# An attention and mixture-of-experts layer: the last expert's result joined by a one-hot matmul instead of an indirect scatter-add, with the last eight weight chunks read from bf16 copies

**Profiler page.** The page is one execution under the profiler, slowest core; times in us unless marked ns, Lnnn a source line. Parts: engine busy times, 40 slices in busy tenths (PEclk is TensorE's granted clock), DMA queues, the critical chain, the costliest instruction groups (busy, mean ns, idle before and its releaser), DMA issues.

```text
span 2529.5 us, 41571 instructions; the slowest of 8 cores (2505.3 to 2529.5 us)
## 1 busy us (share of the span) xinstructions
PE 2024.5 (80%) x15321; PEld 1447.8 (57%) x15321; DVE 957.1 (38%) x2430; ACT 833.9 (33%) x1107; POOL 212.6 (8%) x294
## 2 busy tenths in 40 slices
PE   4799999999999999988776176767878687678760
PEld 2367777777777777776332055545655465456540
DVE  3545454544444544533254632222222222122117
ACT  4245555554555455566255000000000000000005
POOL 0000000000000000010000021111111111111000
PEclk9899999999999999999888578988989899799885
DMA  6578685858585767699898689999999999999997
GB/s 165 162 92 106 101 109 101 109 101 109 101 109 101 106 96 117 109 125 110 154 221 182 109 102 215 238 225 233 227 236 234 227 232 228 221 237 224 240 254 273
DMA packets 65639, 419.94 MB, mean 166 GB/s; under 512 B 10210, under 2 KB 10756, under 8 KB 37508
## 3 DMA queue, kind: packets, MB, share of 16 engines
q0 software_dynamic: 30528, 243.55, 62.3%
q1 hardware_dynamic: 33552, 173.03, 21.0%
q10 hardware_dynamic: 1364, 0.70, 0.1%
HBM read 589.48 MB, written 156.24 MB: 295 GB/s over the span
## 4 chain that ended last, share of the span: by engine, by line
PE 59%; DMA 19%; DVE 7%; another core or an unknown queue 5%; issue 3%; ACT 3%; DVEq 2%; ACTq 1%; POOLq 1%; POOL 0%; SPq 0%
PE pA L620 18%; DMA s_w1c<-w 13%; PE pS L540 8%; PE pF L574 8%; PE pY L1194 6%; PE pG L1179 5%; PE pV L1179 5%; PE pF L586 4%; DMA s_w2c<-w 2%; DVEq L344 2%; DMA s_xr<-x 1%; PE pF L428 1%; DMA sc_w<-w 1%; DVE s_oh L1119 1%
## 5 line engine op out<-in xcount | busy, mean ns | idle before, releaser
L728 ACT ACTIVATE s_et<-pS,s_bias 128x1024 bf16<-128x1024 f32 x512 | 570.5, 1115 | 472.7 <-PE pS L540 471.0
L620 PE MATMUL pA<-s_v,s_et 128*128 128x257 bf16 x4096 | 547.6, 274 | 17.7 <-DVE s_oc L645 8.0
L620 PEld LDWEIGHTS pA<-s_v,s_et 128*128 128x128 bf16 x4096 | 389.1, 98 | 133.4 <-issue 60.7
L1231 ACT ACTIVATE s_gs<-pG 128x512 bf16<-128x512 f32 x128 | 76.5, 597 | 889.8 <-PE pG L1179 889.8
L1179 PE MATMUL pG<-s_xgT,s_w1c 128*128 128x256 bf16 x2048 | 257.5, 289 | 128.8 <-DMA s_w1c<-w 127.2
L540 PE MATMUL pS<-s_qt,s_kt 128*128 128x256 bf16 x2048 | 308.5, 273 | 0.5 <-ACT s_et L728 0.5
L1179 PEld LDWEIGHTS pG<-s_xgT,s_w1c 128*128 128x128 bf16 x2048 | 211.0, 104 | 167.6 <-issue 133.0
L1194 PE MATMUL pY<-s_w3c,s_hb 128*128 128x512 bf16 x1024 | 257.0, 409 | 34.6 <-DMA s_w3c<-w 34.6
L1263 DVE TENSOR_TENSOR s_hb<-pV,s_gs 128x512 bf16<-128x512 f32 x128 | 88.4, 690 | 482.2 <-PE pV L1179 481.5
L1179 PE MATMUL pV<-s_xgT,s_w2c 128*128 128x256 bf16 x2048 | 241.8, 278 | 28.2 <-DMA s_w2c<-w 28.1
L1179 PEld LDWEIGHTS pV<-s_xgT,s_w2c 128*128 128x128 bf16 x2048 | 203.4, 100 | 71.8 <-issue 34.9
(11 more groups left out here) (222 smaller groups left out, 1583.6 us busy)
## 6 DMA issues: line engine op xcount, KB each, us to landing
sc_w<-w POOLq DMA_DIRECT2D x105, 1024.0 KB, 12.3
s_w1c<-sc_w SPq DMA_DIRECT2D x35, 1024.0 KB, 22.2
s_w2c<-sc_w SPq DMA_DIRECT2D x35, 1024.0 KB, 29.7
s_w3c<-sc_w SPq DMA_DIRECT2D x35, 1024.0 KB, 38.2
s_w1c<-w POOLq DMA_DIRECT2D x29, 1024.0 KB, 49.8
s_w2c<-w POOLq DMA_DIRECT2D x29, 1024.0 KB, 58.1
s_w3c<-w POOLq DMA_DIRECT2D x29, 1024.0 KB, 66.7
s_xstage<-x SPq DMA_DIRECT2D x16, 512.0 KB, 5.3
```

The lines of the kernel that those rows point to most:

```text
L620: ins = t.matmul(pA[qt][:, 0:257], s_et[q % 4][:, i * 256 + qt * 128: i * 256 + qt * 128 + 128], s_v[h % 2][:, kt * 257:(kt + 1) * 257], s ...
L728: s.activation(s_et[q % 4][:], pS[q % 2][:], AF.Exp, bias=s_bias[:, h % 2:h % 2 + 1], scale=SCALING).then_inc(exp_s, 1)
L1231: s.activation(s_gs[c % 2][:, k * 512:(k + 1) * 512], pG[k][:], AF.Silu).then_inc(silu_s, 1)
```

**Starting point.**

| what | value |
| --- | --- |
| median of 3 runs | 2536.09 us (2526.72 to 2618.79) |
| the profiled execution's own time | 2531.07 us |
| span of its slowest core (core 1) | 2529.5 us (cores: 2505.3 to 2529.5) |
| TensorE busy | 2024.5 us, 80% |
| VectorE / ScalarE / GpSimd busy | 957.1 / 833.9 / 212.6 us |
| chain that ended last, by engine | PE 59%, DMA 19%, DVE 7% |
| time from issue to landing, one plain chunk's w1, w2, w3 | 49.8, 58.1, 66.7 us |
| the same for a chunk read from the copies | 22.2, 29.7, 38.2 us |
| TensorE on one chunk, undisturbed at the full granted clock | 3.49 (`pG`) + 3.45 (`pY`) + 3.49 (`pV`) us |

**Computes.**

```
x = x + LN(attn(LN(x)))                  # differential attention, 8 heads; x is 2048 x 1024 per core
h = LN(x)
probs = softmax(silu(h @ rw1) @ rw2 over the experts)          # 16 experts
w, idx = top_k(probs of each expert, 256 tokens); w = w / sum(w)
for e in 16 experts:                     # expert weights are float32, 3 x 1024 x 2048 each
    g = h[idx[e]]                        # 256 tokens
    y = (silu(g @ w1[e]) * (g @ w2[e])) @ w3[e] * w[e]
    acc[idx[e]] += y
out = x + LN(acc)
```

**Change tried.** Five things change.

1. Expert 15 is no longer scattered. VectorE builds, at chunk 57, the transposed one-hot matrix `s_ohT` (its 256 slots against 2048 tokens, bf16), scales the expert's result to bf16 (`s_yb`), and TensorE adds it to each token tile in PSUM: two float32 identity matmuls bring `acc` in, four bf16 matmuls add the one-hot product. Statistics and normalisation then read PSUM (`pN`, two tiles in turn) and no longer SBUF.
2. All 16 `acc` tiles have a buffer of their own and are loaded from chunk 61 on, after scatter 14; before, 12 had one, loaded after scatter 15, and four were loaded late.
3. The `x2` tiles 6 to 11 are loaded after chunk 62 and 12 to 15 after chunk 63 (the last) is done; before, all were issued by the end of chunk 61.
4. There are still 35 copied chunks, but 27 of them are spread over chunks 5 to 55 and the last eight, 56 to 63, are all copies; before, 35 were spread evenly over 5 to 63.
5. GpSimd issues the scatter of expert e in front of the load of chunk 4e+9 instead of 4e+10.

The diff, without the hunks that declare and load the constant `s_itok` and the semaphores:

```diff
@@ -82,6 +84,11 @@
 
 
     sb = nc.alloc_sbuf_tensor
+
+    def sb_at(name, where, shape, dt):
+        nc.sbuf_base = where
+        return nc.alloc_sbuf_tensor(name, shape, dt)
+
     RING, SLOT, TOP = 5, 24576, 229344
     s_identf = sb("s_identf", [128, 128], F32)
     s_iota = sb("s_iota", [128, 256], BF16)
...
@@ -182,27 +189,35 @@
 
     s_smT = sb("s_smT", [128, 256], BF16)
     s_wres = sb("s_wres", [128, 256], F32)
+    s_oh_mark = nc.sbuf_base
     s_oh = sb("s_oh", [128, NT * 256], BF16)
     s_idx = sb("s_idx", [128, 2 * E], mybir.dt.uint32)
     s_idxf = sb("s_idxf", [128, 2 * E], F32)
     s_wcol = sb("s_wcol", [128, 2 * E], F32)
 
+    s_xg_mark = nc.sbuf_base
     s_xg = [sb(f"s_xg{i}", [128, 2 * 1024], BF16) for i in range(2)]
     s_xgT = [sb(f"s_xgT{i}", [128, 2 * 1024], BF16) for i in range(2)]
     s_gs = [sb(f"s_gs{i}", [128, 1024], BF16) for i in range(2)]
     s_hb = [sb(f"s_hb{i}", [128, 1024], BF16) for i in range(2)]
+    s_ye_mark = nc.sbuf_base
     s_ye = [sb(f"s_ye{i}", [128, 2 * 1024], F32) for i in range(2)]
     assert nc.sbuf_base <= TOP - RING * SLOT
 
 
 
-    s_x2f, s_acc = [], []
-    for i in range(NT):
-        nc.sbuf_base = TOP - SLOT * ((0, 3, 4)[i // 6] + 1) + 4096 * (i % 6)
-        s_x2f.append(sb(f"s_x2f{i}", [128, D], F32))
-    for i in range(12):
-        nc.sbuf_base = TOP - SLOT * ((2, 1)[i // 6] + 1) + 4096 * (i % 6)
-        s_acc.append(sb(f"s_acc{i}", [128, D], F32))
+    nc.sbuf_base = base_mark
+    s_itok = sb("s_itok", [128, T], F32)
+    assert nc.sbuf_base <= base_mark + 10 * 1024
+    s_ohT = sb_at("s_ohT", s_oh_mark, [128, 2 * T], BF16)
+    s_yb = sb_at("s_yb", s_xg_mark, [128, 2 * 1024], BF16)
+
+
+    place = (0, 3, 4, 2, 1)
+    home = [TOP - SLOT * (place[k // 6] + 1) + 4096 * (k % 6) for k in range(30)]
+    s_x2f = [sb_at(f"s_x2f{i}", home[i if i < 6 else i + 12], [128, D], F32) for i in range(NT)]
+    s_acc = [sb_at(f"s_acc{i}", home[6 + i] if i < 12 else home[28 + i - 12] if i < 14 else s_ye_mark + 4096 * (i - 14),
+                   [128, D], F32) for i in range(NT)]
 
 
     nc.psum_base = 0
...
@@ -226,6 +241,8 @@
     pG = [nc.alloc_psum_tensor(f"pG{i}", [128, 512], F32) for i in range(2)]
     pV = [nc.alloc_psum_tensor(f"pV{i}", [128, 512], F32) for i in range(2)]
     pY = [nc.alloc_psum_tensor(f"pY{i}", [128, 512], F32) for i in range(4)]
+    nc.psum_base = 0
+    pN = [[nc.alloc_psum_tensor(f"pN{i}{d}", [128, 512], F32) for d in range(2)] for i in range(2)]
     nc.psum_base = 2
     pXG = [nc.alloc_psum_tensor(f"pXG{i}", [128, 1024], BF16) for i in range(2)]
...
@@ -732,7 +750,9 @@
 
 
     NCAST = 35
-    CAST = [RING + ((k + 1) * (E * NDC - RING) - 1) // NCAST for k in range(NCAST)]
+    LAST = 8
+    CAST = [RING + ((k + 1) * (E * NDC - LAST - RING) - 1) // (NCAST - LAST) for k in range(NCAST - LAST)]
+    CAST += range(E * NDC - LAST, E * NDC)
 
     def cast_matrix(g, u):
         n, i = divmod(u, 3)
...
@@ -1103,15 +1123,13 @@
         for u in range(12 * H + 3, 3 * NCAST):
             cast_matrix(g, u)
         for c in range(RING, NCH):
-            if c % NDC == 2:
-                if c >= 10:
-                    scatter(g, (c - 10) // NDC)
-                if (c + 2) // NDC < E:
-                    gather(g, (c + 2) // NDC)
+            if c % NDC == 1 and c >= 9:
+                scatter(g, (c - 9) // NDC)
+            if c % NDC == 2 and (c + 2) // NDC < E:
+                gather(g, (c + 2) // NDC)
             if c not in CAST:
                 load_chunk(g, c)
         scatter(g, E - 2)
-        scatter(g, E - 1)
 
     def lists_vector(v, e):
         if e:
...
@@ -1264,47 +1282,91 @@
                              s_gs[c % 2][:, k * 512:(k + 1) * 512]).then_inc(mul_v, 1)
             if c % NDC == 0 and e + 2 < E:
                 lists_vector(v, e + 2)
-        v.drain()
-        scale_out(v, E - 1)
-
+            if c == NCH - 7:
+
+                v.wait_ge(itok_in, 16)
+                for b in range(2):
+                    ins = v.tensor_scalar(s_ohT[:, b * T:(b + 1) * T], s_itok[:], s_idxf[:, 2 * E - 2 + b:2 * E - 1 + b],
+                                          None, ALU.is_equal)
+                ins.then_inc(ohT_v, 1)
+
+        v.wait_ge(y_t, NCH)
+        for st in range(2):
+            for dc in range(2):
+                ins = v.tensor_scalar(s_yb[:, st * 1024 + dc * 512: st * 1024 + (dc + 1) * 512],
+                                      pY[2 * st + dc][:], s_wcol[:, 2 * E - 2 + st:2 * E - 1 + st], None, ALU.mult)
+        ins.then_inc(ye_v, 1)
+
+
+    def load_x2f(y, a, b):
+        for i in range(a, b):
+            y.dma_start(s_x2f[i][:], sc_x2.ap()[i * 128:(i + 1) * 128, :]).then_inc(x2f_in, 16)
+
+    def load_acc(y, a, b):
+        for i in range(a, b):
+            y.dma_start(s_acc[i][:], sc_acc.ap()[i * 128:(i + 1) * 128, :]).then_inc(acc_in[i // 2], 16)
 
     def last_sync(y):
+        y.wait_ge(y_t, 60)
+        load_x2f(y, 0, 6)
+        y.wait_ge(y_t, 61)
+        y.wait_ge(scat_out, 32 * (E - 1))
+        load_acc(y, 0, 6)
+        load_acc(y, 14, 16)
+        y.wait_ge(y_t, 62)
+        load_acc(y, 6, 12)
+        y.wait_ge(y_t, 63)
+        load_x2f(y, 6, 12)
+        y.wait_ge(y_t, 64)
+        load_acc(y, 12, 14)
+        load_x2f(y, 12, 16)
         for i in range(NT):
-            y.wait_ge(y_t, 60 + i // 6)
-            y.dma_start(s_x2f[i][:], sc_x2.ap()[i * 128:(i + 1) * 128, :]).then_inc(x2f_in, 16)
-        y.wait_ge(y_t, NCH)
-        y.wait_ge(scat_out, 32 * E)
-        for i in range(12):
-            y.dma_start(s_acc[i][:], sc_acc.ap()[i * 128:(i + 1) * 128, :]).then_inc(acc_in[i], 16)
-        for i in range(NT):
-            if i < 4:
-                y.wait_ge(nf_s, i + 1)
-                y.wait_ge(out_v, i + 1)
-                y.dma_start(s_acc[i][:], sc_acc.ap()[(12 + i) * 128:(13 + i) * 128, :]).then_inc(acc_in[i], 16)
             y.wait_ge(out_v, i + 1)
             y.dma_start(out_t.ap()[i * 128:(i + 1) * 128, :], s_x2f[i][:]).then_inc(out_out, 16)
         y.wait_ge(out_out, 16 * NT)
 
+    def last_tensor(t):
+
+        t.wait_ge(ohT_v, 1)
+        for i in range(NT):
+            if i == 0:
+                t.wait_ge(mul_v, 2 * NCH)
+            if i >= 2:
+                t.wait_ge(nf_s, i - 1)
+            t.wait_ge(acc_in[i // 2], 32)
+            for dc in range(2):
+                t.matmul(pN[i % 2][dc][:], s_identf[:], s_acc[i][:, dc * 512:(dc + 1) * 512], start=True, stop=False)
+            if i == 0:
+                t.wait_ge(ye_v, E)
+            for dc in range(2):
+                for b in range(2):
+                    ins = t.matmul(pN[i % 2][dc][:], s_ohT[:, b * T + i * 128: b * T + (i + 1) * 128],
+                                   s_yb[:, b * 1024 + dc * 512: b * 1024 + (dc + 1) * 512],
+                                   start=False, stop=(b == 1))
+            ins.then_inc(sum_t, 1)
+
     def last_vector(v):
         for i in range(NT + 1):
             if i < NT:
-                v.wait_ge(acc_in[i % 12], 16 * (i // 12 + 1))
+                v.wait_ge(sum_t, i + 1)
                 if i >= 4:
                     v.wait_ge(nf_s, i - 3)
-                stats(v, s_acc[i % 12][:, 0:512], s_acc[i % 12][:, 512:1024], s_fs[i % 4], lnf_v)
+                stats(v, pN[i % 2][0][:], pN[i % 2][1][:], s_fs[i % 4], lnf_v)
             if i == 0:
                 v.wait_ge(x2f_in, 16 * NT)
             else:
                 v.wait_ge(nf_s, i)
-                v.tensor_add(s_x2f[i - 1][:], s_x2f[i - 1][:], s_acc[(i - 1) % 12][:]).then_inc(out_v, 1)
+                v.tensor_add(s_x2f[i - 1][:], s_x2f[i - 1][:], s_acc[i - 1][:]).then_inc(out_v, 1)
 
     def last_scalar(s):
         for i in range(NT):
             st = s_fs[i % 4]
             s.wait_ge(lnf_v, i + 1)
             rstd(s, st)
-            s.activation(s_acc[i % 12][:], s_acc[i % 12][:], AF.Identity,
-                         bias=st[:, 6:7], scale=st[:, 5:6]).then_inc(nf_s, 1)
+            for dc in range(2):
+                ins = s.activation(s_acc[i][:, dc * 512:(dc + 1) * 512], pN[i % 2][dc][:], AF.Identity,
+                                   bias=st[:, 6:7], scale=st[:, 5:6])
+            ins.then_inc(nf_s, 1)
 
 
     def tensor_program(t):
...
@@ -1345,6 +1408,8 @@
         residual_sync(y)
         stage_end(y, 1)
         proj_sync(y)
+        y.wait_ge(list_v, 1)
+        y.dma_start(s_itok[:], iota_tok[:]).then_inc(itok_in, 16)
         ffn_sync(y)
         last_sync(y)
```

More of the change, by code:

```diff
@@ L44, in host_constants @@
         "c_sum16b": same.astype(bfdt),
+        "c_iota_tok": np.broadcast_to(np.arange(T, dtype=np.float32), (128, T)).copy(),
         "c_low16": (same & (part[:, None] < part[None, :])).astype(np.float32),
@@ L71, in build_program @@
     low16 = dram_in("c_low16", (128, 128))
+    iota_tok = dram_in("c_iota_tok", (128, T))
     listrow = dram_in("c_list", (128, 1280), BF16); steps = dram_in("c_steps", (128, GEO + 3 * ITERS))
@@ L277, in build_program @@
```

(4 more changed lines are left out.)

**Effect.** The edit cost 1.1% of the run time.

The changed kernel took 2558.78 us (median of 4 runs, 2555.37 to 2560.59) against 2533.23 us before: a ratio of 1.0108, 95% interval 1.008 to 1.0136. It is about 1.1% slower, 27 us by the ratio. Some executions show the cores of one die at a lower clock and take longer, such as the one of 2618.79 us before; the ratios leave these out. The profiled execution took 2560.29 us, with a span of 2558.4 us on its slowest core, core 0.

A forecast was written before the change was run, and what follows sets the result against it. The prediction took the DMA engines to bound the kernel over the experts (share 1.02). Its terms, +4 - 12 + 10 us, summed to about nothing: 2534 us, range 2512 to 2560, with chance 0.92 of staying within 2%.

The forecast's parts named there:

- the experts' end: End of the experts' matmuls: where it was or up to 15 us later, taken as +4 us.
- the first addition 12 us sooner: Between last matmul and last stage: scatter and acc load leave the path, 17 us gained, 12 us taken as realised.
- the pace of the last stage: Last stage: 3.4 to 3.7 us a tile instead of 2.92, giving back 8 to 12 us over 16 tiles.
- the forecast sum: Whole kernel: +4 - 12 + 10 us, about nothing.
- The scatter and the load leave the path: Between last matmul and first statistics: the statistics start some 4 us after the matmuls, a gain of 17 us.
- Part is not realised, since the first addition waits for x2 tiles: First addition: waits for x2 tiles issued only after the last chunk, so 12 us of the 17 are taken.
- The case for a clearly slower end: Last stage: TensorE runs the join at the lower clock, over 5 us a tile, ending near 2575 us; slower chance 0.04.
- 15 us of further gain possible: Kernel end: earlier scatters and a lighter queue at the end may save 15 us more than counted.

**Why the prediction was wrong.**

The prediction forecast a sum of about nothing: the experts' end +4 us, the first addition 12 us sooner, the pace of the last stage +10 us. The kernel measured 1.1% slower (ratio 1.0108, 1.008 to 1.0136). The main cause is in the last stage and has two parts. The first addition waits for all 16 x2 tiles, and the last of these now stand in SyncE's queue behind the loads of acc: in the mean of the cores the step from the first statistics to the first addition grew by 24.7 us. And the join shares two PSUM tiles, so that a tile takes 4.04 us instead of 2.90: 17.1 us. With each x2 tile awaited by itself the kernel took 2534.65 us, 22 us less by the ratios (1.0108 less 1.0021, of 2530 us); with four PSUM tiles 2537.9 to 2539.4 us, at 2.95 us a tile; with both 2518.65 us, a ratio of 0.9961 (0.995 to 0.9972) to the kernel before. Of the 29 us between the forecast sum (+2) and the mean core (+31.3), the wait on x2 holds 20 and the pace 7. The time of 2558.78 us still lies inside the stated range of 2512 to 2560 us; that is owed to the width of the range.

**The experts' end: the number came out, the reasoning did not; this was luck.** The forecast was 0 to 15 us later, +4 taken, and the last scaling started 5.0 us later in the mean of the cores. The working was that the last plain chunk (one read from the float32 weights) would be chunk 55, that the matmuls would end some 100 us after its arrival instead of 43, and that it would arrive 50 to 65 us sooner. These terms give 8 us sooner to 7 us later, not 0 to 15 later. And by the formula in the diff chunks 54 and 55 are copies too, so the last plain chunk is 53 and eleven chunks end the stage. In the mean of the cores the matmuls ended 128.4 us after TensorE took up that chunk, against 43.6 us before, and TensorE took it up 79.7 us sooner (2319.2 against 2398.9 us). The terms were too small by 28 us and by 15 to 30 us, and these errors nearly cancel. The 43 us also count from the arrival of the chunk's first tile alone; its last tile, w3, let TensorE go at 2432.5 us on the slowest core, 22 us before the end. With the new order of chunks and scatters alone the kernel took 3 us more (ratio 1.0012, 1.0001 to 1.0024), so the order neither paid nor cost much.

**The scatter and the load leave the path: right in the main.** A gain of 17 us was forecast between the last matmul and the first statistics. From the last scaling to the first statistics 19.0 us became 3.5, a gain of 15.5 us. On six cores this step took 2.0 us; on the other two, where TensorE still waited 6.3 and 4.4 us for acc, it took 8.5 and 7.8.

**"Part is not realised, since the first addition waits for x2 tiles": the mechanism was right and the size was not.** This is the step that failed. The term was set at 5 us lost out of 17, with no working shown; the wait took 24.7 us more than the same step before, and turned a forecast gain of 12 us at the first addition into a loss of 14 (2469.2 to 2483.4 us). The prediction said that these tiles are issued only after the last chunk, and did not price what stands ahead of them. They stand in SyncE's queue behind 16 tiles of acc, and those stand behind the scatter of expert 14. On the slowest core this scatter was issued at 2426.6 and 2428.5 and the first load of acc could go at 2443.55:

```profile
2423.00 3.28 SPq L1303 DMA_DIRECT2D s_x2f<-sc_x  x6
2443.55 13.24 SPq L1307 DMA_DIRECT2D s_acc<-sc_acc  x14
2456.89 9.89 SPq L1303 DMA_DIRECT2D s_x2f<-sc_x  x6
2466.88 3.29 SPq L1307 DMA_DIRECT2D s_acc<-sc_acc  x2
2470.21 5.78 SPq L1303 DMA_DIRECT2D s_x2f<-sc_x  x4
```

This is SyncE's own queue in the trace of the changed kernel: start, length, instructions. After 2443.55 it issues 26 tiles of 512 KB, 13.6 MB, one behind the other. The last chunk's matmuls ended at 2461.2, but the queue came to the tiles that wait for this only at 2466.9; on all eight cores it came there after the last matmul. So it was the queue, and not the end of the last chunk, that set when these tiles were issued. At the 328 GB/s that the window from 2440 to 2480 us shows, 13.6 MB are an estimated 42 us, and 2443.5 plus 42 is 2485; the last tile let VectorE go at 2489.8. On the eight cores the stretch took 45.7 to 57.4 us, 50.8 in the mean, so the estimate is on the low side. The trace of the kernel before allowed it too: its windows show 229 GB/s (2300 to 2400 us) and 301 GB/s (2480 to 2530 us), by which 13.6 MB take an estimated 45 to 60 us, and the diff gives the order of the queue. That the loads of acc in front are what makes the wait long is read from this queue; no run put the x2 tiles ahead of them.

Before the change the x2 tiles were in SBUF by the time they were wanted, and the loads of acc ran beside the additions. The rows of the kernel before (the window, SyncE's loads of x2 and of acc, and the first addition, which waited for ScalarE and not for a load):

```profile
2480.00:2530.00 50.00, 0.00 (x0) 0.00 (x0) 41.23 (x86) 30.56 (x62) 0.00 (x0) 0.50 0.79 301
2404.15 47.03 SPq L1274 DMA_DIRECT2D s_x2f<-sc_x  x16
2471.40 7.94 SPq L1278 DMA_DIRECT2D s_acc<-sc_acc  x12
2481.68 1.22 DVE L1299 TENSOR_TENSOR s_x2f<-s_x2f,s_acc 128x1024 f32<-128x1024 f32 x1 [1.77 <-ACT s_acc L1306]
```

The first statistics started at 2476.2, so the path held 4.8 us of these loads.

**The pace: the mechanism was right, the size low.** The forecast was 3.4 to 3.7 us a tile, 8 to 12 us over 16 tiles; it was 4.04 us and 17.1 us. The round trip (a tile's statistics and normalisation, then the matmuls of the tile after next in the PSUM tile that came free) was put at 4.1 us plus the matmuls, shared by two tiles. The matmuls were sized well for the full granted clock: two in float32 take 1.88 to 1.96 us and four in bf16 1.03. Two terms were missed. First, at the full clock a round trip took 7.7 us (2507.70 to 2515.43 us) and not 7: from the statistics to the end of the normalisation 4.3 us, since normalising from PSUM in two halves takes 1.45 us instead of 1.24, then 0.4 us until TensorE starts, 2.8 us of matmuls and 0.2 us until the next statistics. Second, some tiles ran at the lower granted clock (1.2 GHz). TensorE now stands some 2 us for a free PSUM tile. After such a pause of 2.34 us, ahead of 2520.35, the float32 matmuls took 3.37 us, at a granted clock of 0.55; in the first tile after the long wait on x2 they took 3.75 and the bf16 ones 1.91, at 0.50. That round trip took 9.6 us (2515.43 to 2525.03). The second term is the smaller one: on two cores only the first tile after the wait on x2 was slow, and their pace was still 3.90 us; on the other six, with one to four more slow tiles, it was 4.04 to 4.17 us. With four PSUM tiles the pauses go, a tile's matmuls take 2.6 us, and VectorE sets the pace at 2.95 us. The Trainium skill, "Perfetto Trace Analysis", section "Matmuls", asks that independent matmul groups rotate through different PSUM banks so that the evacuation of one overlaps the matmuls of the next. The trace agrees that this overlap sets the pace, and shows that it takes enough banks: two pairs of banks in turn gave 4.04 us a tile and four pairs gave 2.95.

**The case for a clearly slower end did not come true.** The prediction named as its strongest danger that TensorE would run the join at the lower clock for the whole last stage, over 5 us a tile, and that the kernel would end near 2575 us. With 5 us a tile its own terms give some 25 us more than before (+4, -12 and +33), not the 39 that lead to 2575. The lower clock came in single tiles only, and the larger cost was the wait on x2, which the prediction had named and then priced at 5 us. On the other side it held 15 us of further gain possible, from earlier scatters and a lighter queue at the end; with the new order alone no gain showed.

The gain of the join did exist. With both waits taken away the kernel is 0.4% faster than before, 10 us.

**What to carry to other kernels.**

When a change moves loads later or adds loads in front of them, price the last one from the whole queue: what releases the first, then all the bytes ahead of it at the rate of that stretch. A single wait for "all tiles there" at the head of a pipeline turns the last load into the start of the pipeline; a semaphore for each tile cost nothing here and gave 22 us. When work that ran from SBUF is moved into PSUM, count the round trip of a buffer (write, statistics, normalise, free) and divide by the number of buffers: it must be below the time of the engine that set the pace before. Here 7.7 us over two buffers was above VectorE's 2.9 us a tile, and over four it is below. When a forecast rests on which chunk is the last of its kind, work the formula out for the last few chunks. And when an end result matches, check the terms one by one, since two wrong ones can cancel.

**What the runs showed of the hardware.**

A float32 matmul of 128x512 is recorded as two rows, and two such matmuls take 1.88 us at the full granted clock; sixteen bf16 matmuls of the same shape take 3.62 us (the rows below), so one in float32 takes 0.94 us against 0.226, 4.2 times as much.

```profile
2457.57 3.62 PE L1212 MATMUL pY<-s_w3c,s_hb 128*128 128x512 bf16 x15
2461.02 1.88 PE L1338 MATMUL pN<-s_acc,s_identf 128*128 128x512 f32 x4
```

The first row is a down product of sixteen matmuls of which one record is missing. The Trainium skill, "FP8 and Floating Point Precision", section "TensorE Precision Notes", says that true FP32 takes 4 passes through the array; the trace agrees, at 4.2.

The length of the pause before a tile did not decide its clock. On core 0 a pause of 2.34 us was followed by a float32 pair at the lower granted clock (3.37 us), and one of 1.99 us (ahead of 2512.44) by a pair at the full clock (1.96 us). On core 1 two pauses of 2.33 us were followed by a pair of 1.96 us (at 2500.33, granted clock 1.00) and by one of 3.11 us (at 2508.24, granted clock 0.60), and on core 2 a pause of 1.99 us by a pair of 3.60 us. No rule is drawn from them.
